# A graph network of four layers on one core: layer 2's last lower knot read from a node table, layer 1's sums kept by feature

## The chip, the cores and the metric

The kernel runs on one core of a Trainium2 chip. The metric is the device time of one execution in microseconds (us), as the median of several runs. Engines: PE is the matrix engine (PEld its weight loads), DVE the vector engine, ACT the scalar engine, POOL GpSimd, SP the engine whose queue issues most DMAs.

## The reference

There are 12,500 nodes with 32 features, and 400,000 edges (`src`, `dst`; `dst` sorted). Four graph layers follow one another, each as `x = layernorm(x + layer(x))`: layer 0 attention, layer 1 an edge network in both directions, layer 2 a spline convolution, layer 3 a mean of neighbours. Layer 2 gives each edge two coordinates; each has five knots, and a hat function that is non-zero on at most two of them:

```
out[src] += sum over k0, k1 of hat0[k0] * hat1[k1] * x[dst] @ weight[k1 * 5 + k0]   # 32 -> 32
out = out / max(degree(src), 1) + x @ root_weight + bias
```

The five hat values of a coordinate sum to 1. Layer 1 computes, for an edge and for its reverse, `relu(x_f @ A + x_p @ B + attr @ C + b)`, sums these 64 values over the edges of a node, and sends the sums and the degree through small matrices.

## The kernel before

Edges are sorted into 944 chunks (`CHX`) of 512, four per partition (`TPC`), so that the edges of a chunk share one block of 128 destination nodes; there are 98 blocks. A stage is a `Block` in which each engine runs its own program over all chunks, written out by `staggered`: in every turn of the loop each engine does its steps for chunks that lie some lags apart, in the order listed. All waits are on semaphores. f32 matmuls go as two instructions each, transposes and bf16 matmuls as one.

The stages that matter here, by time: the flow stage of layer 1 (L1445 to L1491), the backward sums `fb` (`collect_by_feature`, L1284), the node stage of layer 1 (L1554 to L1607), and layer 2's messages (L1614 to L1810), then `pb`, which sums the messages.

**Layer 2's messages.** `read_nodes` (L1748) reads the features of each edge's destination: a one-hot matrix of the chunk times the block's rows of `X_parts`, three bf16 parts of 32 columns each, 12 matmuls into `ps_g`. DVE's `spread_low` (L1773) multiplies them by the five lower hats: `U` for knots 0 to 3 (128 columns an edge) and `U_last` for knot 4. `turn_U` (L1739) transposes both (4 and 1 transposes) into `ps_lo` and `ps_hi`. ACT's `keep_UT` (L1708) copies them to `U_lo` and `U_hi`. `by_weights` (L1728) multiplies by the weights, f32, 160 columns: for each of four edges one matmul with `w_lo` (L1733) and one with `w_hi` (L1735) into `ps_v`. DVE's `weigh` (L1786, instruction L1789) multiplies the five results by the upper hats, and `add_pairs`, `add_fours` and `message` add them up. POOL's `places` and ACT's `hats` prepare the hat values; SP loads the edge record and the one-hots; ACT's queue stores the message. The orders, each with its lag in chunks:

```
staggered(act, (4, store), (0, hats), (1, keep_UT), chunks=CHX)
staggered(pe, (2, by_weights), (1, turn_U), (0, read_nodes), chunks=CHX)
staggered(dve, (3, add_fours), (0, spread_low), (3, message), (2, weigh), (2, add_pairs), chunks=CHX)
```

`ps_v` has two buffers, `ps_g`, `ps_lo` and `ps_hi` one each. Every buffer that a DMA fills has four places (`RING`).

**Layer 1.** In the flow stage `sum_up` (L1456) multiplies the one-hots `on` (as weights, 128 columns) by `H` (65 moving columns), and `add` (L1487) adds a 128x65 result to `acc`. `fb` does the same for the reversed edges with `H` as weights, into `back_T` by feature; it zeroes `back_T` first (L1330). The node stage takes the source degree out of `back_T` by 98 tiny matmuls (L1557), turns `acc` block by block (L1565), adds it to `back_T` (`hT`, L1599), and runs three matrices (L1571, L1578, L1585).

Of the kernel before, what the change touches and what calls it, by code (L numbers as in the profile page):

```python
# [14 lines left out]
P = 128  # L15
# [38 lines left out]
def build(nc, t):  # L54

    with ExitStack() as top:
# [42 lines left out]
        acc = sbuf(top, "acc", [P, NB, HW])  # L99
# [28 lines left out]
        def add_to_block(b, width, sums):  # L128
            a = acc[:, bass.ds(b, 1), 0:width].rearrange("p o f -> p (o f)")
            return nc.vector.tensor_tensor(a, a, sums, ALU.add)  # L130

# [4 lines left out]
        def by_node_again(name, sums, width):  # L136

            with ExitStack() as ctx:
                ps_b = [psum(ctx, f"ps_back_{name}{k}", 512) for k in range(2)]
                back_ok, kept_ok = sem(ctx, f"{name}_back"), sem(ctx, f"{name}_kept")  # L140
                with nc.Block() as block:
# [11 lines left out]
                    def _(act):  # L153
                        for k in range(NS):
                            act.wait_ge(back_ok, k + 1)
                            act.copy(acc[:, k * GB:(k + 1) * GB, 0:width],
# [416 lines left out]
        with ExitStack() as ctx:  # L573
# [3 lines left out]
            with nc.Block() as block:  # L577
# [5 lines left out]
                def _(dve):  # L583
                    dve.memset(s_max[:], -BIG)
                    dve.memset(acc[:], 0.0)
# [466 lines left out]
        by_node_again("k0", sums_T, SW)  # L1052
        weighted.close()
        layer0.close()
        sort.close()
        layer1 = top.enter_context(ExitStack())
        flow_parts = sbuf(layer1, "flow_parts", [P, NB, 3, 2 * FH], BF16)
        with ExitStack() as ctx:
# [10 lines left out]
            with nc.Block() as block:  # L1069
# [37 lines left out]
                def _(dve):  # L1107
# [3 lines left out]
                    dve.tensor_scalar(small[:, 0, :], acc[:, :, D], 1e-30, None, ALU.max).then_inc(step, 1)  # L1111
                    dve.wait_ge(step, 1)
                    dve.reciprocal(small[:, 1, :], small[:, 0, :]).then_inc(step, 1)
                    dve.wait_ge(step, 2)
                    dve.tensor_tensor(tmp[:], acc[:, :, 0:D], small[:, 1, :].unsqueeze(2).to_broadcast([P, NB, D]),
                                      ALU.mult).then_inc(step, 1)
                    dve.wait_ge(step, 3)
                    dve.tensor_tensor(X[:], X[:], tmp[:], ALU.add).then_inc(step, 1)
                    dve.wait_ge(step, 4)
                    layernorm_dve(dve, tmp[:], small, step, 4, root_ok, root_from)  # L1120
                    dve.sem_inc(x_ok, 1)
                    dve.memset(acc[:], 0.0)
# [161 lines left out]
        def collect_by_feature(name, source, idx_table, rel, blk, width, sums):  # L1284

            with ExitStack() as ctx:
# [6 lines left out]
                with nc.Block() as block:  # L1293
# [35 lines left out]
                    def _(dve):  # L1329
                        dve.memset(sums[:], 0.0)  # L1330
# [18 lines left out]
        with ExitStack() as ctx:  # L1349
# [19 lines left out]
            with nc.Block() as block:  # L1369
# [61 lines left out]
                def _(pe):  # L1431
# [24 lines left out]
                    def sum_up(c, u, r):  # L1456
# [3 lines left out]
                        for j in range(TPC):  # L1460
                            last = pe.matmul(ps_s[r % 2][:, 0:HW], on[:, r, j, :], H[:, r, 0, j, :],
                                             start=j == 0, stop=j == TPC - 1)
# [512 lines left out]
def reused(c, ring=RING):  # L1975

    return not isinstance(c, int) or c >= ring
# [55 lines left out]
```

## Time and profile before

| | |
|---|---|
| median of 3 runs | 23,324.85 us (23,309.7 to 23,332.37) |
| the profiled execution's own time | 23,319.64 us |
| its span, first to last instruction | 23,317.9 us |
| granted PE clock, mean of the span | 0.798 of 2.4 GHz |
| busy: PE, DVE, POOL, ACT | 18,866.5, 15,263.8, 10,555.8, 6,205.9 us |

Stages follow each other with a barrier between them, so each has its own bound; a share over the whole span mixes them.

### The profile page before, as it was taken

The numbers are of one execution on the slowest core, as the hardware profiler recorded it, in microseconds if no ns is written. First come the engines' busy times: TensorE is split into PE (matmuls) and PEld (weight loads), VectorE is DVE, ScalarE is ACT, GpSimd is POOL, SyncE is SP. The second block draws the span as 40 slices with busy tenths as digits, with TensorE's granted clock in tenths as the row PEclk, the third lists the DMA queues.
The fourth block names the chain that finished last, engine by engine and source line by source line (L and its number), as shares of the span: only waits on it lengthen the run. The fifth ranks groups of instructions, "written<-read, shape, count | busy, mean of one in ns | idle before, by whom it ended". The sixth has DMA issues, their size and how long they took to land. (4 is left out here: it accounts for less than half of the span.)

```text
span 23317.9 us, 674776 instructions
## 1 busy us (share of the span) xinstructions
PE 18866.5 (81%) x173936; PEld 16079.9 (69%) x173937; DVE 15263.8 (65%) x37526; ACT 6205.9 (27%) x21497; POOL 10555.8 (45%) x12591
## 2 busy tenths in 40 slices
PE   9888888778877779988899998778888887778533
PEld 9777777756667767767677776668888885555322
DVE  7666666655578888865555556646666666656665
ACT  0111111122235532224433331113333331124211
POOL 0677777744444456610033336722222227720375
PEclk9555555555579999989999999979999999965555
DMA  2011111022244454444477774322222221122223
GB/s 114 24 26 26 26 26 26 24 62 64 64 104 133 133 123 125 126 105 183 183 228 228 228 225 119 102 49 68 68 68 68 68 68 47 49 49 83 75 70 57
DMA packets 2158237, 2162.98 MB, mean 93 GB/s; under 512 B 365594, under 2 KB 1863514, under 8 KB 2150490
## 3 DMA queue, kind: packets, MB, share of 16 engines
q1 hardware_dynamic: 1634906, 1330.94, 18.5%
q0 software_dynamic: 387328, 769.26, 14.3%
q10 hardware_dynamic: 135936, 61.93, 0.9%
q8 instruction: 37, 0.61, 0.0%
q14 instruction: 30, 0.25, 0.0%
HBM read 1330.55 MB, written 830.18 MB: 93 GB/s over the span
## 5 line engine op out<-in xcount | busy, mean ns | idle before, releaser
L447 POOL DMA_INDIRECT edges_a<-rec_s,slot x3136 | 3048.1, 972 | 1576.0 <-issue 1537.2
L1400 POOL DMA_INDIRECT rows<-flow_src,idx x944 | 891.5, 944 | 3095.3 <-ACT idx L1410 3076.8
L1733 PE MATMUL ps_v<-w_lo,U_lo 128*128 128x160 f32 x7552 | 1741.6, 312 | 573.6 <-ACT U_hi L1712 573.6
L499 PE MATMUL ps_l<-places,onT_s 98*128 98x98 f32 x6272 | 1927.3, 452 | 0.0
L1237 POOL DMA_INDIRECT rows_xd<-x_src,idx_xd x944 | 1007.1, 1067 | 1626.4 <-ACT idx_xd L1247 1415.2
L499 PEld LDWEIGHTS ps_l<-places,onT_s 98*128 98x128 f32 x6272 | 1718.3, 335 | 33.2 <-issue 0.2
L1733 PEld LDWEIGHTS ps_v<-w_lo,U_lo 128*128 128x128 f32 x7552 | 1204.5, 190 | 670.1 <-ACT U_hi L1712 670.1
L1735 PE MATMUL ps_v<-w_hi,U_hi 128*128 128x160 f32 x7552 | 1643.2, 299 | 0.0
L1781 DVE TENSOR_TENSOR U<-hat,ps_g 128x512 f32<-128x512 f32 x944 | 648.7, 687 | 1213.0 <-PE ps_g L1757 1210.9
L818 PE MATMUL ps_s_sa<-ident,rows_sa 128*128 128x128 f32 x7552 | 1137.5, 296 | 375.2 <-DVE s_max L869 301.4
L646 POOL DMA_INDIRECT rec_sb<-edges_a,idx_sb x944 | 889.5, 942 | 1112.4 <-ACT src_rel L660 728.9
L1686 POOL TENSOR_TENSOR apart<-place,knots 128x40 f32<-128x40 f32 x944 | 239.7, 254 | 2523.7 <-DVE msg L1808 2523.3
L775 POOL DMA_INDIRECT rows_sa<-s_src_rows,idx_sa x944 | 889.6, 942 | 1010.6 <-DVE idx_sa L608 569.7
L546 DVE TENSOR_TENSOR picked<-ps_l,on_src_s 128x392 f32<-128x392 f32 x784 | 443.8, 566 | 1338.7 <-PE ps_l L501 1338.7
L1485 DVE TENSOR_TENSOR pre<-ps_h,rows 128x512 f32<-128x512 f32 x944 | 652.5, 691 | 996.9 <-PE ps_h L1451 975.5
L818 PEld LDWEIGHTS ps_s_sa<-ident,rows_sa 128*128 128x128 f32 x7552 | 958.6, 198 | 448.9 <-DVE s_max L869 314.7
L927 POOL DMA_INDIRECT rows_e<-s_src_rows,idx_e x944 | 1021.1, 1082 | 532.2 <-issue 353.3
L1322 PE MATMUL ps_s_pb<-on_pb,rows_pb 128*32 128x128 f32 x7552 | 960.7, 273 | 343.5 <-DMA rows_pb<-spline_msgs,idx_pb 284.1
L1735 PEld LDWEIGHTS ps_v<-w_hi,U_hi 128*128 128x128 f32 x7552 | 1231.5, 190 | 0.0
L1322 PE MATMUL ps_s_fb<-on_fb,rows_fb 128*65 128x128 f32 x7552 | 980.9, 276 | 297.2 <-DMA rows_fb<-flow_back,idx_fb 237.4
L1260 PE MATMUL ps_s_xd<-rows_xd,on_xd 128*128 128x96 bf16 x3776 | 461.3, 273 | 898.5 <-DMA rows_xd<-x_src,idx_xd 839.3
L967 PE MATMUL ps_s_e<-on_e,H_e 128*33 128x128 f32 x7552 | 1018.6, 279 | 159.2 <-DVE sums_T L134 122.1
(281 smaller groups left out, 50455.7 us busy)
## 6 DMA issues: line engine op xcount, KB each, us to landing
flow_src<-rows_fs SPq DMA_DIRECT2D x944, 256.0 KB
onT<-dst_one_hots SPq DMA_DIRECT2D x1888, 128.0 KB
flow_back<-H SPq DMA_DIRECT2D x944, 130.0 KB
dst_one_hots<-onT_sa SPq DMA_DIRECT2D x944, 128.0 KB
onT_e<-dst_one_hots SPq DMA_DIRECT2D x944, 128.0 KB
rec<-edges_a SPq DMA_DIRECT2D x1888, 64.0 KB
x_src<-rows_xs SPq DMA_DIRECT2D x944, 96.0 KB
s_src_rows<-rows_sb SPq DMA_DIRECT2D x944, 66.0 KB
```

Source lines behind the costliest of these rows:

```text
L447: pool.indirect_dma_start(rows_a, bass.IndirectOffsetOnAxis(ap=slot[:, r, j:j + 1], axis=0), rec[:, r, j, :], None).then_inc(scattered[r], 16)
L499: pe.matmul(ps_l[r % 2][:, j * NB:(j + 1) * NB], onT[:, r % RING, j * P:(j + 1) * P], before, start=True, stop=False)
L646: pool.indirect_dma_start(rec[:, r].rearrange("p j w -> p (j w)"), None, edges_a, bass.IndirectOffsetOnAxis(ap=idx[:, r, :], axis=0)).then ...
L775: pool.indirect_dma_start(rows[:, r].rearrange("p j w -> p (j w)"), None, s_src_rows, bass.IndirectOffsetOnAxis(ap=idx[:, r, :], axis=0)). ...
L818: last = pe.matmul(ps_s[r % 2][:, j * P:(j + 1) * P], rows[:, r, j, D:D + 1].to_broadcast([P, P]), ident[:], start=True, stop=True)
L927: pool.indirect_dma_start(rows[:, r].rearrange("p j w -> p (j w)"), None, s_src_rows, bass.IndirectOffsetOnAxis(ap=idx[:, r, :], axis=0)). ...
L967: last = pe.matmul(ps_s[r % 2][0:D + 1, 0:P], H[:, r % RING, j, :], on[:, r, j, :], start=j == 0, stop=j == TPC - 1)
L1237: pool.indirect_dma_start(rows[:, r].rearrange("p j w -> p (j w)"), None, source, bass.IndirectOffsetOnAxis(ap=idx[:, r, :], axis=0)).then ...
L1322: last = pe.matmul(ps_s[r % 2][0:width, 0:P], rows[:, r, j, :], on[:, r, j, :], start=j == 0, stop=j == TPC - 1)
L1400: pool.indirect_dma_start(rows[:, r, :], None, flow_src, bass.IndirectOffsetOnAxis(ap=idx[:, r, :], axis=0)).then_inc(rows_in[r], 16)
L1733: pe.matmul(o, U_lo[:, r % 2, j * P:(j + 1) * P], w_lo[:].rearrange("k a o -> k (a o)"), start=True, stop=False)
L1735: last = pe.matmul(o, U_hi[:, r % 2, :], w_hi[:, j, :, :].rearrange("k a o -> k (a o)"), start=False, stop=True)
```

## The change

Layer 2 uses that the hats sum to 1. With `W4` the weights of lower knot 4, the lower sum is `x @ W4 + sum over k0 < 4 of hat0[k0] * x @ (W[k0] - W4)`. The term `x @ W4` doesn't depend on the edge's coordinates: a new stage computes it for each node, and keeps it beside the features in `node_table`, 192 columns a part, three bf16 parts. `read_nodes` reads all 192 columns straight into `ps_v`, and `by_weights` adds to them by accumulation; `U_last`, `ps_hi`, `U_hi` and `w_hi` go. The same is done for the upper knots: weights less those of the last, whose hat is 1.

```
@@ -L2 table stage, new@@
+ node_table = sbuf(spline_in, "node_table", [P, NB, 3, UW], BF16)   # UW = D + KS * D = 192, LK = 4
+ # SP: 9 loads of weight pieces. PE, per step of 7 blocks (14 steps): turn X, then
+     matmul(ps_m[:, q*VW : q*VW + KS*D], xT[:, (k-1) % 2, q*P:(q+1)*P], w_last)   # waits part_ok 5*(k-2)+2
+ # DVE: wait w_in; three subtractions of weights; x_rest = X; split(x_rest -> node_table[:, :, k, 0:D])
+ # DVE, per step, 7 x 160 columns: copy to part 0, subtract, copy to part 1, subtract, copy to part 2
@@ -L2 messages@@
- rings of RING (4), staggered(..., ring=RING)
+ rings of DEEP (8), staggered(..., ring=DEEP)
 def read_nodes(c, u, r):
     load_blocks(pe, blk_a, c, r)
-    if c >= 1: pe.wait_ge(U_ok, c * 2)
+    pe.wait_ge(VB_ok, c + 1)
     pe.wait_ge(onT_in[r], ...)
     b = block_of(pe, r)
     for j in range(TPC):
         for k in range(3):
-            pe.matmul(ps_g[:, j*D:(j+1)*D], onT[:, r, j*P:(j+1)*P], X_parts[b, k], start=k == 0, stop=k == 2)
+            pe.matmul(ps_v[r % 2][:, j*VW:j*VW + UW], onT[:, r, j*P:(j+1)*P], node_table[b, k],
+                      start=j % 2 == 0 and k == 0, stop=True)
 def by_weights(c, u, r):
     pe.wait_ge(UT_ok, c + 1)
-    pe.wait_ge(VB_ok, c + 1)
     for j in range(TPC):
-        pe.matmul(o, U_lo[:, r % 2, j*P:(j+1)*P], w_lo, start=True, stop=False)
-        pe.matmul(o, U_hi[:, r % 2, :], w_hi[:, j], start=False, stop=True)
+        pe.matmul(ps_v[r % 2][:, j*VW + D:j*VW + UW], U_lo[:, r % 2, j*P:(j+1)*P], w_d, start=False, stop=True)
 def turn_U(c, u, r):
-    pe.wait_ge(U_ok, c * 2 + 2); pe.wait_ge(UT_ok, c)
-    4 transposes into ps_lo, 1 into ps_hi
+    pe.wait_ge(U_ok, c + 1)
+    4 transposes into ps_lo[r % 2]
- staggered(pe, (2, by_weights), (1, turn_U), (0, read_nodes), chunks=CHX)
+ staggered(pe, (0, read_nodes), (1, by_weights), (0, turn_U), chunks=CHX, ring=DEEP)
- staggered(act, (4, store), (0, hats), (1, keep_UT), chunks=CHX)
+ staggered(act, (5, store), (0, hats), (2, keep_UT), chunks=CHX, ring=DEEP)
- staggered(dve, (3, add_fours), (0, spread_low), (3, message), (2, weigh), (2, add_pairs), chunks=CHX)
+ staggered(dve, (0, spread_low), (1, weigh), (1, add_pairs), (1, add_fours), (1, message), chunks=CHX,
+           ring=DEEP)
- # POOL places: wait msg_ok for chunk c - RING; knots and apart 5 wide
+ # POOL places: wait msg_ok for chunk c - DEEP; knots and apart 4 wide; hat[..., 4] set to 1 once
@@ -flow stage of layer 1@@
-            pe.matmul(ps_s[r % 2][:, 0:HW], on[:, r, j, :], H[:, r, 0, j, :], ...)
+            pe.matmul(ps_s[r % 2][0:HW, 0:P], H[:, r, 0, j, :], on[:, r, j, :], ...)
+ dve.memset(flow_sums[:], 0.0)          # 65 x 12544, at the start
-    add_to_block(block_of(dve, r), HW, ps_s[r % 2][:, 0:HW])
+    add_by_feature(flow_sums, block_of(dve, r), ps_s[r % 2][0:HW, 0:P])
@@ -after it@@
- dve.tensor_copy(deg_dst[:], acc[:, :, FH])
+ 98 matmuls as L1557 on flow_sums, then a DVE copy to deg_dst
- collect_by_feature("fb", ..., back_T)
+ collect_by_feature("fb", ..., flow_sums, fresh=False)     # adds to the same sums, no memset
@@ -node stage of layer 1@@
-  turn(pe, ps_t, acc[:, k*GB:(k+1)*GB, :], HW)              # and DVE's hT = ps_t + back_T
-  pe.matmul(ps_f[0:FH, a:z], w_f2[:], hT[:, (k-1) % 2, a:z], ...)
+  pe.matmul(ps_f[0:FH, a:z], w_f2[:], h[:, a:z], ...)       # h: flow_sums of the step's blocks
@@ -layer 0's end, layer 2's end@@
- acc, its memsets and add_to_block
+ by_node_again writes to a table given to it; layer 0's x + sums / denominator in a block of its own (4 DVE steps)
```

## Rows read from the trace of the kernel before

**Rows 1.** Windows: length, busy PE, PEld, DVE, ACT, POOL, clock, DMA share, GB/s:

```profile
11620.00:14086.00 2466.00, 2441.44 (x21677) 1875.81 (x21678) 1383.28 (x2827) 920.36 (x2830) 891.54 (x944) 1.00 0.79 227
14120.00:15370.00 1250.00, 971.52 (x7489) 798.51 (x7488) 851.52 (x1872) 177.81 (x929) 937.53 (x934) 1.00 0.43 100
15610.00:19270.00 3660.00, 3087.91 (x31072) 2980.95 (x31071) 2386.92 (x5645) 1240.72 (x3766) 854.95 (x2822) 1.00 0.23 67
21870.00:23200.00 1330.00, 456.93 (x3740) 273.02 (x3740) 829.61 (x1872) 178.99 (x936) 999.50 (x937) 0.50 0.32 69
```

**Rows 2.** Groups by line, layer 2 messages: count, busy us, mean ns, idle us before:

```profile
L1789 DVE TENSOR_TENSOR V<-ps_v,hat 128x640 f32<-128x640 f32 x944 | 770.3, 816 | 1.8 <-PE ps_v L1735 1.8
...
L1781 DVE TENSOR_TENSOR U<-hat,ps_g 128x512 f32<-128x512 f32 x944 | 648.7, 687 | 1213.0 <-PE ps_g L1757 1210.9 <-ACT hat L1705 2.1
...
L1711 ACT COPY U_lo<-ps_lo 128x512 f32<-128x512 f32 x944 | 552.5, 585 | 1157.3 <-PE ps_hi L1746 1157.3
...
L1796 DVE TENSOR_TENSOR pairs<-V 128x256 f32<-128x256 f32 x944 | 401.0, 425 | 32.1
...
L1801 DVE TENSOR_TENSOR fours<-pairs 128x128 f32<-128x128 f32 x944 | 275.6, 292 | 32.4
...
L1808 DVE TENSOR_TENSOR msg<-fours,V 128x128 f32<-128x128 f32 x944 | 267.9, 284 | 0.4
```

**Rows 3.** Timeline, layer 2 message loop, one chunk: start us, duration us:

```profile
17000.61 0.54 PE L1733 MATMUL ps_v<-w_lo,U_lo 128*128 128x160 f32 x2 [0.61 <-ACT U_hi L1712]
...
17001.26 0.44 PE L1733 MATMUL ps_v<-w_lo,U_lo 128*128 128x160 f32 x2
...
17002.89 0.60 PE L1744 MATMUL ps_lo<-ident,U 128*128 128x128 f32 x4
...
17003.44 0.45 PE L1757 MATMUL ps_g<-X_parts,onT 128*128 x12
...
17004.04 0.69 DVE L1781 TENSOR_TENSOR U<-hat,ps_g 128x512 f32<-128x512 f32 x1 [1.28 <-PE ps_g L1757]
...
17004.50 0.54 PE L1733 MATMUL ps_v<-w_lo,U_lo 128*128 128x160 f32 x2 [0.61 <-ACT U_hi L1712]
```

**Rows 4.** Timeline of the table read in the emit stage of layer 1:

```profile
11199.77 0.75 DVE L170 TENSOR_SCALAR onT_fs<-ps_i_fs,node_id 128x512 bf16<-128x512 f32 x1 [0.47 <-PE ps_i_fs L164]
...
11201.08 0.98 PE L1181 MATMUL ps_x_fs<-flow_parts,onT_fs 128*128 x12 [0.16 <-issue]
```

**Rows 5.** Timeline of one chunk of layer 1's flow stage:

```profile
12003.24 0.83 PE L1451 MATMUL ps_h<-flow_parts,onT 128*128 x12
...
12003.91 0.28 PE L1439 MATMUL ps_t<-ident,rec 128*128 128x128 f32 x1
...
12004.03 1.00 PE L1461 MATMUL ps_s<-H,on 128*128 128x65 f32 x8
...
12004.87 1.08 PE L1445 MATMUL ps_h<-w_c,recT 128*128 128x512 f32 x2
```

**Rows 6.** Timeline, layer 1's node stage: degree matmuls, first blocks:

```profile
15372.95 41.33 PE L1557 MATMUL ps_deg<-ident,back_T 1*128 1x1 f32 x196 [3.55 <-PEq L74]
...
15417.15 1.75 PE L1048 MATMUL ps_t<-ident,acc 128*65 128x128 f32 x7 [1.18 <-DVE hT L1599]
```

**Rows 7.** Timeline, three-part split of node products, two steps:

```profile
10199.15 1.08 DVE L1127 CAST flow_parts<-ps_m 128x896 bf16<-128x896 f32 x1
...
10204.65 1.08 DVE L1127 CAST flow_parts<-ps_m 128x896 bf16<-128x896 f32 x1
```

**Rows 8.** Timeline ahead of the layer 2 message loop and its start:

```profile
15586.97 3.43 DVE L1038 TENSOR_TENSOR X<-X,small 128x3136 f32<-128x3136 f32 x1
...
15606.88 0.69 PE L1757 MATMUL ps_g<-X_parts,onT 128*128 x12 [35.81 <-DVE X_parts L182]
...
15612.16 0.74 PE L1735 MATMUL ps_v<-w_hi,U_hi 128*128 128x160 f32 x2
...
15613.23 0.74 PE L1735 MATMUL ps_v<-w_hi,U_hi 128*128 128x160 f32 x2
```

More of the change, by code:

```diff
@@ L1049, in turn, with _ @@
             return last
-        by_node_again("k0", sums_T, SW)
+        with ExitStack() as ctx:
+            sums = sbuf(ctx, "sums_n", [P, NB, SW])
+            by_node_again("k0", sums_T, SW, sums)
+            step = sem(ctx, "k0_step")
+            with nc.Block() as block:
+                @block.vector
+                def _(dve):
+                    dve.tensor_scalar(sums[:, :, D], sums[:, :, D], 1e-30, None, ALU.max).then_inc(step, 1)
+                    dve.wait_ge(step, 1)
+                    dve.reciprocal(sums[:, :, D], sums[:, :, D]).then_inc(step, 1)
+                    dve.wait_ge(step, 2)
+                    dve.tensor_tensor(sums[:, :, 0:D], sums[:, :, 0:D], sums[:, :, D:].to_broadcast([P, NB, D]),
+                                      ALU.mult).then_inc(step, 1)
+                    dve.wait_ge(step, 3)
+                    dve.tensor_tensor(X[:], X[:], sums[:, :, 0:D], ALU.add)
+        clear_semaphores()
         weighted.close()
@@ L1109, in _ @@
                     dve.memset(xT[D:D + 1, :, :], 1.0).then_inc(one_ok, 1)
[L1111 to L1120, printed above, removed]
+                    layernorm_dve(dve, tmp[:], small, step, 0, root_ok, root_from)
                     dve.sem_inc(x_ok, 1)
-                    dve.memset(acc[:], 0.0)
                     for k in range(NS):
@@ L1329, in _ @@
                     def _(dve):
-                        dve.memset(sums[:], 0.0)
+                        if fresh:
+                            dve.memset(sums[:], 0.0)
                         dve.sem_inc(added, 2)
@@ L1495, in build, with degrees, _ @@
         layer1.close()
+        def degrees(pe, out):
+            for b in range(NB):
+                last = pe.matmul(out[:, b:b + 1], flow_sums[FH:HW, b, :], ident[FH:HW, FH:HW], start=True, stop=True)
+            return last
         with ExitStack() as ctx:
+            ps_d = psum(ctx, "ps_deg_dst", 512)
+            deg_ok = sem(ctx, "deg_ok")
             with nc.Block() as block:
+                @block.tensor
+                def _(pe):
+                    degrees(pe, ps_d).then_inc(deg_ok, 1)
                 @block.vector
                 def _(dve):
-                    dve.tensor_copy(deg_dst[:], acc[:, :, FH])
-        backward = top.enter_context(ExitStack())
-        back_T = sbuf(backward, "back_T", [HW, NB, P])
-        collect_by_feature("fb", flow_back, idx_ba, src_rel, blk_b, HW, back_T)
+                    dve.wait_ge(deg_ok, 1)
+                    dve.tensor_copy(deg_dst[:], ps_d[:, 0:NB])
+        clear_semaphores()
+        collect_by_feature("fb", flow_back, idx_ba, src_rel, blk_b, HW, flow_sums, False)
         with ExitStack() as ctx:
```

287 lines of the change are left out of this document (157 added, 130 removed).

## The prediction

> **What bounds the kernel now.** I read the windows view first [rows 1], since shares of the whole span mix stages. Its four rows are the flow stage of layer 1, the backward sums, layer 2's messages and layer 3's sums. The flow stage has PE busy for 2,441 of 2,466 us, so what is added to its matmuls there is paid in full. In layer 2's messages PE is busy for 84%, at the full clock of 2.4 GHz, DVE for 65%, DMA for 23%.
>
> The timeline then shows one chunk of that loop [rows 3]. It repeats after 3.89 us (17000.61 to 17004.50), and 944 of them make 3,670 us. PE goes through eight f32 instruction pairs of 160 columns, 0.27 us each (six of them from 17001.26 to 17002.89); five transposes, 0.11 each (17002.89 to 17003.44); and twelve short reads. Then it is idle for 0.61 us until ACT has copied `U_hi`. So the loop is PE's own 3.28 us and one exposed trip through ACT: the transposes of a chunk stand right ahead of the matmuls that need them. DVE waits 1.28 us in each chunk for the reads [rows 2, 3]: it is not the bound.
>
> **The new loop, part by part.** All in us after the start of a chunk's first read.
>
> The read grows from 32 to 192 columns. No row has 192 bf16 columns. The nearest below is 128 columns at 0.056 each (twelve from 12003.24 to 12003.91 [rows 5]); above is the 0.136 of one 160-column f32 instruction [rows 3]. The first is nearer in kind, and its time follows the columns: 192/128 x 0.056 = 0.084. Where the reads start from an idle PE, the registers of the second and third part are worked out between them: twelve then last 0.98 instead of 0.83 [rows 4, 5], 0.07 more for each of two. The wider reads hide some of that; I take 0.08. Read: 12 x 0.084 + 0.08 = 1.09.
>
> The f32 matmuls are halved: 4 x 0.27 = 1.09, so 1.09 goes. A weight load of f32 behind a short bf16 matmul shows by some 0.02. Four transposes take 0.44 instead of 0.55.
>
> PE alone would need 1.09 + 1.11 + 0.44 = 2.64. But the read of chunk t now writes `ps_v`, of which there are two. PE's order is read(t), by_weights(t-1), turn(t), read(t+1); and read(t+1) needs the buffer of chunk t-1, whose matmuls stand just ahead of it. So after by_weights(t-1) has ended, PE can only do four transposes, while DVE must do all of `weigh`. Chain: reads 1.09, load 0.02, matmuls to the start of the last instruction 7 x 0.136 = 0.95, its duration 0.30 (0.43 for a pair less 0.136 [rows 3]), signal 0.06, `weigh` 0.82 [rows 2], signal and issue of the next read 0.17. The signals: from the end of the last read to the start of U, with two register steps on the way, 0.15 go by (17003.89 to 17004.04 [rows 3]). `weigh` waits for one semaphore alone, so 0.06 of that; the read has its block register behind the wait, so 0.17. The read's upper end is 0.56: from the end of DVE's comparison (11200.52) to a read that it releases (11201.08 [rows 4]), with a load of block numbers in between. Such a load comes once in 4 chunks, a loop's end once in 8, and both are issued after the transposes, under `weigh`; what sticks out I put at 0.05 a chunk. The lower end of both together is 0.1. Sum: 1.09 + 0.02 + 0.95 + 0.30 + 0.06 + 0.82 + 0.17 + 0.05 = 3.46. With the signals at their lower end and nothing sticking out 3.28, with 0.15 and 0.56 for them 3.94. Reads at their upper end of 0.136 would add another 0.5, but that row is f32.
>
> What else must fit into 3.46: DVE does U (0.69), V (0.82), pairs, fours and msg (0.43, 0.29, 0.28 [rows 2]), now each on the one before, with about 0.35 of waits: 2.86. U starts about 0.4 after the last read is issued, and ends before by_weights(t-1) does, so `weigh` isn't late for it and the transposes start at once. ACT's copy of 0.59 [rows 2] starts after the transposes and is needed only after the next reads: 0.8 spare. `U_last` and `U_hi`, 0.28 and 0.27, leave engines that wait anyway: nothing. The deeper rings and the shorter POOL and ACT operations: nothing, as no load was waited for. SP still issues two loads a chunk, over 57 instead of 49 GB/s of record and one-hots. POOL's three small operations, held back until now by the message of the chunk before, run ahead. **Loop: 944 x (3.46 - 3.89) = -406.**
>
> **The table stage, new.** Its form is that of layer 1's node products: five DVE operations on each step, 5.50 us from one first copy to the next for 896 elements a partition [rows 7]. Here they are 1,120: x 1.25 = 6.9; PE's part of a step at half clock (14 f32 instructions of 160 columns at 0.27, as 15612.16 to 15613.23 has four in 1.07 [rows 8], is 3.8) lies under the last three. 14 x 6.9 = 97. Ahead of it, nine weight loads and three subtractions, 9, and the split of X, which moves here from the message stage. That stage had 16.5 us from the layernorm's end to its first read [rows 8]; new are 97 + 9 + 14 of split + 6 of stage ends and first loads = 126. **+110**; ends 75 (if the three copies run at the double rate that the copy of X has) and 130.
>
> **Flow stage.** `sum_up` now has 65 columns of weights and 128 moving, f32. Its eight instructions took 0.84 (12004.03 to 12004.87 [rows 5]), bound by the 128-column weight loads; now by the moving columns, as the transposes with 0.11 each: 0.87. 944 x 0.03 = **+28**; ends 0 and 80. DVE's add grows by 0.07, in a gap. The zeroing of the sums (10.5) moves here from the backward stage: 0 in all.
>
> **Degree of the destination**: 196 instructions as in [rows 6], +41, and the backward sums then start at a clock of 1.2 GHz, by my estimate for some 20 us more, at up to half speed: +10 (ends 0 and 20). **+51**. **Node stage**: 14 turns of 1.75 less and their DVE sum [rows 6]; the matrices stay in the line, and some waits of theirs come out from under the turns: 24 less a few, **-20**. Layer 0's end in a block of its own, less one memset: **0**.
>
> **Sum:** -406 + 110 + 28 + 51 - 20 = **-237**. The profiled execution took 23,319.6 (span 23,317.9, and 1.7 around it): 23,083. The median of the runs is 5 above it, so I give 23,085. About 0.2%, 47 us, is what a measurement of this kernel can tell from no change.
>
> **Rivals.**
> *The clock* (slower). PE's share in the loop falls from 84% to 76%, with a gap of some 0.8 us in each chunk. Layer 3's sums, PE busy for 34%, ran at 0.50, the backward sums with 78% at 1.00 [rows 1]; matmul pairs at half clock are 0.53 apart instead of 0.27 [rows 8]. If PE fell to 1.2 GHz in the loop, reads and matmuls would double to 2.0 and 2.2 and the cycle be 5.5: 944 x (5.5 - 3.89) = +1,520, with +169 around it about 25,010. It decides from the point where 13% of the chunks run so: (3.71 - 3.46) / (5.5 - 3.46), 3.71 being the cycle at which the loop's gain pays the +169. Against it: the backward sums, with a gap in each chunk too. Chance 0.05.
> The Trainium skill, "TensorE: Matmul & The Clock Gate", section "A second HAM failure mode: psum-queue depth-cycling", says that a kernel which cycles through PSUM buffers with small idles between its groups swings between both clocks; by it the time would lie between 23,085 and 25,010. This trace, which cycles two buffers in the backward sums at a clock of 1.00, disagrees so far.
>
> *A longer turn-round* (about the same). If `weigh` starts later than the end of the matmuls, or the read's issue costs the 0.5 us of its upper end in each chunk, the cycle is 3.6 to 3.94, and the time 23,220 to 23,540. Chance 0.12, a third of it still faster by 0.2%.
>
> *Bound by PE alone* (faster). If the wait for `ps_v` hid under other work, 2.9 to 3.25: 22,560 to 22,890. The order written out speaks against it: 0.03.
>
> *The change doesn't do what it says*: the second matmul of each pair would still be in the trace. The diff has one: 0.01.
>
> **Chances.** The forecast, cycle 3.3 to 3.6: 0.79, all of it faster. With a third of the longer turn-round and the PE case: faster 0.86. Same 0.05, slower 0.09. The range takes the cycle from 3.28 to 3.62 and the table's ends: 22,890 to 23,240.
>
> **What would show it.** L1735's group is gone; the group of reads has 12 a chunk, 0.084 apart; PE's wait before them is named as DVE's V, some 0.7 to 0.8 us; DVE's wait for reads shrinks to about 0.3; the chunk repeats after 3.4 to 3.5. The table stage takes about 120 us. The flow stage's length grows by under 40. Wrong would be: a wait of PE on ACT's copy (then the order, not `weigh`, is the turn-round), a granted clock under 0.95 in the loop, or reads over 0.1 apart.

## The result, and the profile after

The changed kernel takes 22,966.5 us (median of 4 runs, 22,959.4 to 22,974.9), against 23,321.9 for the kernel before on the same chip (4 runs, 23,309.7 to 23,332.4): ratio 0.9848, 95% interval 0.9833 to 0.9864. The forecast of 23,085 had the sign and the range right (22,890 to 23,240), but was too small by a third: it said -237 for the profiled execution, and span against span the change is -344.7 (23,317.9 to 22,973.2).

The two traces, cut at the first instruction of each stage on PE (of the flow stage, the first product with `w_c`) and the last addition of each stage on DVE:

| stretch | before, us | change | forecast |
|---|---|---|---|
| up to the flow stage | 11,626.6 | -1.4 | 0 |
| flow stage | 2,465.1 | -15.3 | +28 |
| last flow add to first backward sum | 18.4 | +28.7 | +41 |
| backward sums | 1,259.7 | +11.9 | +10 |
| node stage | 220.5 | -21.7 | -20 |
| layernorm's end to the first read of layer 2 | 16.5 | +105.5 | +110 |
| layer 2's message loop | 3,674.9 | -464.4 | -406 |
| after the loop | 4,036.1 | +12.1 | 0 |

So one stage, the loop of layer 2, made the gain. The windows view of the changed kernel (length; busy time of PE, PEld, DVE, ACT, POOL; clock, DMA share, GB/s), over the stretches that answer to the first three of [rows 1], and then four short ones: the degree of the destination, the first 3 and the next 20 us of the backward sums, and the table stage:

```profile
11620.00:14070.00 2450.00, 2420.03 (x21683) 1852.35 (x21684) 1452.90 (x2830) 922.09 (x2830) 908.21 (x944) 1.00 0.80 228
14130.00:15385.00 1255.00, 972.22 (x7471) 797.66 (x7469) 841.90 (x1867) 178.18 (x931) 951.27 (x937) 1.00 0.41 99
15720.00:18920.00 3200.00, 2650.48 (x22618) 2346.79 (x22617) 2376.37 (x4711) 1069.59 (x2822) 695.63 (x2815) 1.00 0.26 77
...
14077.00:14122.00 45.00, 40.10 (x193) 40.01 (x193) 2.15 (x4) 0.84 (x8) 2.15 (x3) 0.51 0.01 4
14122.00:14125.00 3.00, 2.87 (x14) 2.90 (x15) 0.70 (x2) 0.19 (x1) 2.39 (x3) 0.50 0.40 107
14125.00:14145.00 20.00, 15.61 (x123) 13.36 (x122) 13.51 (x31) 2.87 (x15) 15.73 (x15) 0.98 0.36 94
15600.00:15714.00 114.00, 75.75 (x280) 61.79 (x280) 106.61 (x78) 10.74 (x12) 0.56 (x3) 0.50 0.01 3
```

Layer 2's loop (third row) kept its clock of 1.00. PE's share in it is 83% (2,650 of 3,200), hardly less than the 84% of before, where the prediction had 76%. The last row is the new table stage, with DVE busy for 106.6 of 114 us and PE at half clock under it.

The groups of layer 2's loop, with what ended the idle time ahead of each:

```profile
L1803 PE MATMUL ps_v<-w_d,U_lo 128*128 128x160 f32 x7552 | 1208.6, 303 | 0.7 <-ACT U_lo L1774 0.7
L1795 PE MATMUL ps_v<-node_table,onT 128*128 x11328 | 1181.4, 248 | 560.1 <-DVE V L1837 549.5 <-DMA onT<-dst_one_hots 10.6
...
L1837 DVE TENSOR_TENSOR V<-ps_v,hat 128x640 f32<-128x640 f32 x944 | 778.5, 825 | 290.3 <-PE ps_v L1803 290.3
L1831 DVE TENSOR_TENSOR U<-hat,ps_v 128x512 f32<-128x512 f32 x944 | 649.6, 688 | 317.8 <-PE ps_v L1795 317.8
L1811 PE MATMUL ps_lo<-ident,U 128*128 128x128 f32 x3776 | 574.1, 275 | 0.8 <-DVE U L1831 0.8
```

The second group of products is gone, the wait for `U_hi` with it (573.6 us in the kernel before), and PE waits for DVE's `V` instead: 549.5 us, 0.58 a chunk. U's wait for reads fell from 1,210.9 [rows 2] to 317.8. Against [rows 2] DVE's own durations hardly moved: V 816 to 825 ns, U 687 to 688.

The timeline of the changed kernel, in order of time: the start of the flow stage, one chunk of it, the degree of the destination, the table stage with two of its fourteen steps, the first read, and one chunk of layer 2's loop.

```profile
11621.84 13.31 POOL L1402 DMA_INDIRECT rows<-flow_src,idx  x1 [1524.57 <-ACT idx L1412]
11623.28 10.51 DVE L1473 MEMSET flow_sums<- 65x12544 f32 x1 [2.56 <-issue]
...
11638.98 1.94 PE L1463 MATMUL ps_s<-on,H 128*65 128x128 f32 x8 [7.19 <-ACT H L1424]
...
12003.37 1.04 PE L1463 MATMUL ps_s<-on,H 128*65 128x128 f32 x8
...
12004.24 1.02 PE L1447 MATMUL ps_h<-w_c,recT 128*128 128x512 f32 x2
...
12005.10 0.83 PE L1453 MATMUL ps_h<-flow_parts,onT 128*128 x12
...
14076.54 40.56 PE L1503 MATMUL ps_deg_dst<-ident,flow_sums 1*128 1x1 f32 x196 [2.04 <-PEq L74]
14122.13 5.49 PE L1323 MATMUL ps_s_fb<-on_fb,rows_fb 128*65 128x128 f32 x32 [5.03 <-DMA rows_fb<-flow_back,idx_fb]
...
15589.07 3.42 DVE L1032 TENSOR_TENSOR X<-X,small 128x3136 f32<-128x3136 f32 x1
...
15641.56 1.32 DVE L1682 CAST node_table<-ps_m_u 128x1120 bf16<-128x1120 f32 x1 [0.18 <-PE ps_m_u L1663]
...
15648.50 1.32 DVE L1682 CAST node_table<-ps_m_u 128x1120 bf16<-128x1120 f32 x1 [0.18 <-PE ps_m_u L1663]
...
15714.54 2.10 PE L1795 MATMUL ps_v<-node_table,onT 128*128 x12 [10.62 <-DMA onT<-dst_one_hots]
...
17003.58 1.25 PE L1795 MATMUL ps_v<-node_table,onT 128*128 x12 [0.58 <-DVE V L1837]
...
17004.66 1.28 PE L1803 MATMUL ps_v<-w_d,U_lo 128*128 128x160 f32 x8
...
17004.98 0.69 DVE L1831 TENSOR_TENSOR U<-hat,ps_v 128x512 f32<-128x512 f32 x1 [0.32 <-PE ps_v L1795]
...
17005.78 0.60 PE L1811 MATMUL ps_lo<-ident,U 128*128 128x128 f32 x4
...
17005.98 0.82 DVE L1837 TENSOR_TENSOR V<-ps_v,hat 128x640 f32<-128x640 f32 x1 [0.31 <-PE ps_v L1803]
...
17006.96 0.38 PE L1795 MATMUL ps_v<-node_table,onT 128*128 x2 [0.58 <-DVE V L1837]
```

The last six rows are a ring, and every step of it can be read off: reads 17003.58 to 17004.66, 1.08; products until DVE starts V at 17005.98, 1.32; V 0.82, to 17006.80; next read at 17006.96, 0.16. Sum 3.38, and 3.395 as the mean over the loop (the products of the first chunk start at 15,720.2 us, those of the last at 18,921.5). V(t) must be weighed before the read of t+2 may overwrite its accumulators, and the products of t stand behind the read of t+1.

Between the two traces a chunk lost 0.51 us, 3.89 to 3.38. PE's own part fell from 3.28 to 2.80, its wait from 0.61 to 0.58 and now for another engine. So nearly all of the gain is work that PE no longer does. The change also brought a new order of steps and rings of eight; no run has these alone, so how much of the gain would have come without them, or they without the table, isn't known.

### The profile page after: what moved, and what is told of

It reads as the page before. It is cut to its first block and busy times, and to the rows that moved or that the text cites. A ratio compares the mean times of both kernels' runs of the same rounds, so it can differ in the third digit from the quotient of the medians.

```text
span 22973.2 us, 652862 instructions
## 1 busy us (share of the span) xinstructions
PE 18509.5 (81%) x165832; PEld 15510.0 (68%) x165833; DVE 15395.3 (67%) x36639; ACT 6049.4 (26%) x20567; POOL 10433.5 (45%) x12591
## 5 line engine op out<-in xcount | busy, mean ns | idle before, releaser
L1795 PE MATMUL ps_v<-node_table,onT 128*128 x11328 | 1181.4, 248 | 560.1 <-DVE V L1837 549.5
L1795 PEld LDWEIGHTS ps_v<-node_table,onT 128*128 128x128 bf16 x11328 | 912.8, 97 | 838.6 <-issue 779.9
L1749 POOL TENSOR_TENSOR apart<-place,knots 128x32 f32<-128x32 f32 x944 | 227.2, 241 | 2204.6 <-DVE msg L1855 2203.9
L1803 PE MATMUL ps_v<-w_d,U_lo 128*128 128x160 f32 x7552 | 1208.6, 303 | 0.7 <-ACT U_lo L1774 0.7
L1300 POOL DMA_INDIRECT rows_pb<-spline_msgs,idx_pb x944 | 996.9, 1056 | 331.1 <-issue 211.3
L165 DVE TENSOR_SCALAR onT_fs<-ps_i_fs,node_id 128x512 bf16<-128x512 f32 x944 | 709.0, 751 | 645.1 <-PE ps_i_fs L159 645.1
```

What stands on the lines that cost most here:

```text
L1300: pool.indirect_dma_start(rows[:, r].rearrange("p j w -> p (j w)"), None, source, bass.IndirectOffsetOnAxis(ap=idx[:, r, :], axis=0)).then ...
L1795: last = pe.matmul(ps_v[r % 2][:, j * VW:j * VW + UW], onT[:, r, j * P:(j + 1) * P], node_table[:, bass.ds(b, 1), k, :].rearrange("p o f - ...
L1803: last = pe.matmul(ps_v[r % 2][:, j * VW + D:j * VW + UW], U_lo[:, r % 2, j * P:(j + 1) * P], w_d[:].rearrange("k a o -> k (a o)"), start= ...
```

## The experiments

My theory after this trace: in layer 2 the **ring over the accumulators** (reads, products, `weigh`, next reads) sets the period, and layer 1 comes out even. The rivals: **VectorE's row** of instructions, each waiting for the one before, sets it (2.5 us of work a chunk); **TensorE's row** of matmuls does; or layer 1 carries a part of the gain. Ratios below are to the kernel before on the same chip, with their 95% intervals.

### The same kernel again

> The changed kernel once more, unaltered, as the measure of what differs between two executions of the same code. Expected: 22,966 us within 15 us, the layer-2 loop at 3.40 us a chunk. The two gather loops fb and pb (code that the change leaves alone in pb, and almost alone in fb) took 1,271.6 and 1,293.8 us after the change, 11.9 and 11.0 us more than before. If that is scatter of an execution, they differ here by several us; if the change causes it, they come out at 1,272 and 1,294 again within 3 us.

22,959.3 us, 0.9846 (0.9829 to 0.9862); period 3.396. The loops of `fb` and `pb` came out at 1,263.2 and 1,291.5 in this trace. Taking all thirteen traces with the new layer 1, `fb` took 1,263 to 1,278 us where the one trace of before has 1,259, and `pb`, unaltered, took 1,275 to 1,294 (before: 1,283; all from the start of the first matmul to that of the last). The +12 behind the loop is scatter. Whether some of the +12 in the backward sums belongs to the change stays open, with a single trace of before against it. The flow stage scatters as much: 2,449 to 2,465 us in the thirteen, against 2,465 before.

### Layer 1 alone

```diff
-        node_table = sbuf(spline_in, "node_table", [P, NB, 3, UW], BF16)
-        w_d = sbuf(spline_in, "w_d", [P, KS, D])
...
+        X_parts = sbuf(top, "X_parts", [P, NB, 3, D], BF16)
...
```

Against the changed kernel: the table stage and the new message stage are gone, and the message stage of the kernel before stands in their place, word for word.

> Only the layer-1 half of the change: its feature-wise sums stay, the layer-2 message stage is that of the kernel before (no node table, no weight differences). My theory, from the stretches of the two traces: layer 1 comes out even (about -1.4 in front of the flow stage, -15.3 in it, +28.7 and +11.9 in the degree stage, -21.7 in the node stage = +2.2 us), so this kernel takes 23,322 us within 25, and the whole gain belongs to layer 2. Rival: layer 1 contributes; then this kernel is faster than before by 50 us or more, or, where the longer wait ahead of the gather costs more alone, slower by 40 or more.

23,366.8 us, 1.0023 (1.0013 to 1.0032): 49 us slower than before, twice what I allowed. The stages of layer 1 were as in the changed kernel (flow -14, gap +29, backward sums +10, node stage -22), and layer 2's loop had its old period, 3.886. The loss is in layer 3, in the loop that writes `x_src`, whose code is the same in both: 944 chunks in 1,157.0 us instead of 1,114.9. The group of its id weight loads shows an idle time of which none is a wait for anyone ("issue"), here in that kernel:

```profile
L159 PEld LDWEIGHTS ps_i_xs<-identb,src_rel 128*128 x3743 | 405.2, 135 | 142.7 <-issue 132.7
```

and the timeline of one round shows where:

```profile
21206.30 0.24 PEld L159 LDWEIGHTS ps_i_xs<-identb,src_rel 128*128 x2 [0.34 <-issue]
21206.30 0.88 PE L159 MATMUL ps_i_xs<-identb,src_rel 128*128 128x128 bf16 x4
21206.76 0.23 PEld L159 LDWEIGHTS ps_i_xs<-identb,src_rel 128*128 x2 [0.23 <-issue]
```

In the middle of four like matmuls TensorE stands for 0.23 us, once in each round of four chunks. By place in the round, the chunks take 0.87, 1.11, **1.56**, 1.37 us, where the kernel before has 0.85, 1.13, 1.34, 1.40.

### The same, its loop moved in TensorE's program

```diff
+                        if name == "xs":
+                            for k in range(8):
+                                went_on(pe, pe_went_on)
                         staggered(pe, (0, spread_ids), (1, read), chunks=CHX)
```

With 8 such increments of a semaphore that nobody waits for, and with 24.

> Layer-1 half alone took 23,367 us, 49 more than the kernel before, and its trace puts 41 of them into the x_src loop of layer 3, whose code the edit does not touch: in every round of four chunks TensorE stands 0.23 us between the first two id matmuls of the third chunk, with no wait ahead of it, 236 x 0.2. This is the same kernel with 8 further semaphore instructions in TensorE's program ahead of that loop, which move the loop's code and cost under 1 us by themselves. Theory: the stop hangs on where the instructions lie; moved, it goes or falls elsewhere, and the kernel takes 23,320 (23,300 to 23,345), as much as before. Rival: the stop comes from the data or from what the edit leaves in memory; then it stays at 1.55 us for the third chunk and 23,367 in all. A move by 8 instructions may be too small to matter; the sister with 24 is for that.

> As the kernel with 8 further semaphore instructions ahead of the x_src loop, with 24. Theory (place of the instructions): the third chunk of each round falls from 1.556 back to about 1.34 us, 23,320 us in all (23,300 to 23,345). Rival (data or memory): 1.556 and 23,367.

23,334.7 us, 1.0009 (0.9999 to 1.0018), and 23,329.8 us, 1.0007 (0.9997 to 1.0016). The third chunk is back at 1.345 and 1.333 us and the loop at 1,117 and 1,116. The same group in the kernel with 24:

```profile
L159 PEld LDWEIGHTS ps_i_xs<-identb,src_rel 128*128 x3744 | 405.2, 135 | 89.6 <-issue 73.3
```

So nothing that the loop reads or computes made the stop. Eight instructions more ahead of it were enough to end it. They move the place of the loop in TensorE's program, and, by less than 1 us as estimated, the moment at which it starts. No run tells these two apart; the place is the likelier cause, since the stop came at the same instruction in round after round. What in the chip stops there these runs do not show. Without it layer 1's half costs 16 to 21 us, less than can be told from no change: the gain of the change is layer 2's.

### VectorE's order

```diff
-                    staggered(dve, (0, spread_low), (1, weigh), (1, add_pairs), (1, add_fours), (1, message), chunks=CHX,
+                    staggered(dve, (2, add_fours), (0, spread_low), (2, message), (1, weigh), (1, add_pairs), chunks=CHX,
                               ring=DEEP)
```

> The changed kernel with the order of VectorE's steps altered and nothing else: add_fours and message are moved out from between weigh and the next spread_low, so each wait on a result of the instruction just ahead is covered by other work. My theory (the ring over the accumulators binds, VectorE has 0.6 us idle a chunk): the time stays within 30 us of the changed kernel, the idle time only moves. Rival (VectorE's chain binds, its waits for its own results being part of the period): each chunk loses the some 0.1 us of those waits, so 944 x -0.1 = -95 us or more.

22,951.2 us, 0.9848 (0.9832 to 0.9865), period 3.396 as before the edit. Its chain of waits (total, times, longest), layer 2's loop:

```profile
DVE U L1831 <- PE ps_v L1795: 732.5, 940, 1.0
PE ps_v L1795 <- DVE V L1837: 557.1, 940, 0.8
```

DVE's idle time is now nearly all ahead of U (732.5 us instead of 317.8 there and 290.3 ahead of V), and PE's wait for V is what it was. VectorE's row is not what binds the changed kernel.

### Two of three parts read

```diff
-                            for k in range(3):
+                            for k in range(2):
                                 last = pe.matmul(ps_v[r % 2][:, j * VW:j * VW + UW], onT[:, r, j * P:(j + 1) * P],
```

> The changed kernel with only two of the three bf16 parts of each table row read into the accumulators: the third part of every table value is left out of what is computed, 4 of the 12 reads of a chunk fall away. My theory (the ring read, products, weigh binds): the reads are part of it at 1.08 / 13 = 0.083 us each, so the period falls by 0.33 us, 944 x 0.33 = about -315 us against the changed kernel, to 22,650 (22,600 to 22,720). Rival (VectorE's chain of instructions in order binds at 3.38): no change, within 30 us, since VectorE's work is the same.

22,615.5 us, 0.9700 (0.9684 to 0.9716); period 3.024, 0.37 less, the loop 2,857.5 us instead of 3,206.8: -349, 0.093 for each read taken out. VectorE does as much as before. PE's reads in that loop:

```profile
L1795 PE MATMUL ps_v<-node_table,onT 128*128 x7550 | 827.2, 248 | 469.5 <-DVE V L1837 469.5
```

Had VectorE's row bound the loop, nothing would have come out of the period; and TensorE's row can't bind it, since its wait for V is still there, 0.50 a chunk. What is left is the ring.

### `weigh` in two halves

```diff
                         for j in range(TPC):
+                            if j == 2:
+                                pe.wait_ge(VB_ok, c * 2 + 2)
...
-                        last.then_inc(V_ok, 1)
+                            if j % 2:
+                                last.then_inc(V_ok, 1)
...
-                        dve.wait_ge(V_ok, c + 3)
-                        dve.tensor_tensor(V[:, r % 2], v[:, :, D:UW].rearrange("p j (k o) -> p j k o", k=KS),
-                                          hat[:, r, :, 1, :].unsqueeze(3).to_broadcast([P, TPC, KS, D]),
-                                          ALU.mult).then_inc(VB_ok, 1)
+                        for h in range(2):
+                            dve.wait_ge(V_ok, c * 2 + 5 + h)
+                            e = slice(2 * h, 2 * h + 2)
+                            dve.tensor_tensor(V[:, r % 2, e], v[:, e, D:UW].rearrange("p j (k o) -> p j k o", k=KS),
+                                              hat[:, r, e, 1, :].unsqueeze(3).to_broadcast([P, 2, KS, D]),
+                                              ALU.mult).then_inc(VB_ok, 1)
```

> The changed kernel with VectorE's multiplication weigh cut into two of two edges each, so that TensorE reads the next chunk's table rows for edges 0 and 1 while VectorE still weighs edges 2 and 3. My theory: the loop's 3.38 us a chunk is a ring round one pair of accumulators (12 table reads 1.08, weight products and their transposes 1.32, weigh 0.82, signal 0.16); half of weigh leaves the ring, so the period falls to about 3.0 us, where VectorE's own instructions then bind (estimate: 2.86 of busy time a chunk plus about 0.1 for the extra instruction), 944 x -0.38 = about -360 us against the changed kernel, 22,600 (22,500 to 22,750). Rival: VectorE's chain of instructions in order is what binds already; then the extra instruction only adds some 0.06 to 0.1 us a chunk, and the kernel is slower by 60 to 95 us. Second rival: TensorE's own row of matmuls binds; then nothing changes, within 30 us.

> The kernel with weigh in two halves once more, unaltered, as the measure beside the two that build on it. Expected: 22,494 us within 15, loop period 2.90 us.

22,494.5 us, 0.9646 (0.9630 to 0.9662), just under the range given. On another chip, where the kernel before took 23,355.7 (38 us more), the same kernel took 22,543.8 us, 0.9650 (0.9637 to 0.9664): 50 us above the time expected, at the same ratio. Period 2.906, the loop 2,745.3 us, -461 for one instruction more on VectorE. The products, too, now tell of their end by halves (`if j % 2`), so the first half of `weigh` need not wait for the products of edges 2 and 3: the ring got shorter at both ends, and the gain stops where the next bound begins. It is 0.1 us a chunk more than I expected: my 2.86 for VectorE's row held 0.35 of waits, and its trace has 0.17. Its groups in the loop:

```profile
L1797 PE MATMUL ps_v<-node_table,onT 128*128 x11280 | 1180.1, 248 | 84.4 <-DVE V L1842 84.4
...
L1842 DVE TENSOR_TENSOR V<-ps_v,hat 128x320 f32<-128x320 f32 x1884 | 830.8, 482 | 0.3 <-PE ps_v L1805 0.3
L1834 DVE TENSOR_TENSOR U<-hat,ps_v 128x512 f32<-128x512 f32 x941 | 647.3, 688 | 161.0 <-PE ps_v L1797 116.6 <-issue 11.5
```

PE's wait for V fell from 549.5 to 84.4 us, and V waits for nobody. The Trainium skill says in "Perfetto Trace Analysis", section "Optimizing Scalar/DVE Operations", that where a vector engine isn't saturated but makes another engine idle, breaking up its instructions may let work complete sooner; this trace agrees: 0.49 us a chunk less, for 0.06 more of VectorE's time (830.8 us over 942 chunks is 0.88, against 0.825).

The chunks are no longer alike. By place in the round of eight they take 2.73, 2.98, 2.82, 3.09, 2.66, 2.77, 2.76, 3.46 us. The timeline of that kernel at the last of them:

```profile
16502.95 0.65 PE L1814 MATMUL ps_lo<-ident,U 128*128 128x128 f32 x4
...
16504.18 1.25 PE L1797 MATMUL ps_v<-node_table,onT 128*128 x12 [0.58 <-DVE V L1842]
```

The first half of V (0.48 long) had started before the transposes and was done by 16503.3; the read came at 16504.18. Between them lie the end of TensorE's loop and a load of four block numbers into its registers, which the trace has with 0.33 us in TensorE's instruction stream. Until now the wait for V had covered most of that.

### Both edits together

> Both edits together: weigh in two halves, and add_fours and message moved out from between weigh and spread_low. With halves alone the loop takes 2.90 us a chunk, TensorE idle for 0.09 of it in front of the table reads, VectorE for 0.17 in front of message and 0.12 in front of U. Theory A (TensorE's own row of 24 matmuls binds now, with the loading of its registers in every fourth chunk): within 30 us of halves, 22,494. Theory B (VectorE binds now, its waits for its own results being part of it): the 0.17 us go, up to -150 us, 22,340 to 22,440.

22,526.9 us, 0.9663 (0.9647 to 0.9679), 32 above halves alone, where theory A had allowed 30; the loop takes 2,769.2 us, 24 more. The gain of theory B did not come. But this doesn't speak for A either: the edit put another instruction into the ring, and the next runs show what binds. The timeline, VectorE, of one chunk of that kernel:

```profile
16601.29 0.69 DVE L1834 TENSOR_TENSOR U<-hat,ps_v 128x512 f32<-128x512 f32 x1 [0.37 <-PE ps_v L1797]
16601.90 0.28 DVE L1860 TENSOR_TENSOR msg<-fours,V 128x128 f32<-128x128 f32 x1
...
16602.10 0.88 DVE L1842 TENSOR_TENSOR V<-ps_v,hat 128x320 f32<-128x320 f32 x2
```

`msg` stands between U and V now, and so in the ring: V starts 0.2 later, the read after it too, and U waits for the read. The steady chunk is 2.85 instead of 2.76.

### Halves, and two of three parts

> weigh in two halves, and only two of the three bf16 parts of each table row read (the third part is left out of what is computed): 4 matmuls of TensorE's 24 a chunk fall away, VectorE's work stays. Theory A (TensorE's row of matmuls binds in halves): the whole of the reads' 4 x 0.09 = 0.35 us goes, loop 2.90 to about 2.55, -330 us. Theory B (VectorE, 2.58 of busy time and about 0.2 of waits for its own results, is right behind): the period stops at about 2.75 us, -140 us (-80 to -180), 22,350. I expect B.

22,487.2 us, 0.9626 (0.9611 to 0.9640), period 2.848: 4 of 24 matmuls away and only 0.06 us a chunk gained, less than theory B's 0.15. Against halves on the same chip (22,543.8) that is -57 us, outside B's -80 to -180 too. VectorE in that kernel:

```profile
16602.66 0.69 DVE L1834 TENSOR_TENSOR U<-hat,ps_v 128x512 f32<-128x512 f32 x1
16603.26 0.88 DVE L1842 TENSOR_TENSOR V<-ps_v,hat 128x320 f32<-128x320 f32 x2
...
16605.42 0.69 DVE L1834 TENSOR_TENSOR U<-hat,ps_v 128x512 f32<-128x512 f32 x1
```

From U to U it takes 2.76 us without a wait for another engine, in this kernel and in the steady chunks of halves alike. With `weigh` in halves VectorE's row is the bound, and TensorE's late chunks (3.45 and 3.08 here too) come on top, because VectorE has no slack to catch up with. Theory A falls. B had the row right and left out the late chunks.

### Halves, and the block numbers loaded earlier

```diff
                     def read_nodes(c, u, r):
-                        load_blocks(pe, blk_a, c, r)
+                        if isinstance(c, int) and c == 0:
+                            load_blocks(pe, blk_a, c, r)
...
                     def turn_U(c, u, r):
+                        if r % QUAD == QUAD - 1:
+                            load_blocks(pe, blk_a, c + 1, 0)
                         pe.wait_ge(U_ok, c + 1)
```

> weigh in two halves, and TensorE's load of the four block registers moved from in front of the table reads (every fourth chunk) to in front of its wait for U in the chunk before. In the trace of halves the chunk that begins a round of eight comes 0.7 us late and the one in the middle of it 0.3: the load takes 0.33 us in TensorE's instruction stream and about as much passes until the next instruction, between the last transpose and the first read. My theory: TensorE is what binds in halves, so what is taken off its stream shows; where U is not yet ready the load costs nothing: gain between 0.2 and 0.6 us for every eight chunks, 118 x 0.4 = about -45 us, 22,450 (22,420 to 22,480). Rival (VectorE's row binds in halves, TensorE's late chunk is caught up): no change, within 15 us of halves.

22,477.3 us, 0.9621 (0.9608 to 0.9635), against 0.9650 for halves on the same chip; medians of five runs 66 us apart, their ranges (22,469 to 22,482 and 22,537 to 22,555) far from each other. The loop is 2,690.3 us instead of 2,746.0. Another 11 us come from the loop that writes `x_src`, whose code is the same: 1,105 us in this kernel and in the last one below, 1,116 to 1,118 in the others with the changed layer 2. The chunk at the round's end fell from 3.46 to 2.94 us, the one in its middle from 3.09 to 2.76; the first rose from 2.73 to 3.03, which leaves 0.47 of the 0.2 to 0.6 expected for eight chunks. That TensorE binds was the wrong reason (VectorE's row does, at 2.76), that the late chunks come on top of it the right one. The timeline of PE in a steady stretch of it:

```profile
16604.60 0.66 PE L1817 MATMUL ps_lo<-ident,U 128*128 128x128 f32 x4
16605.10 1.27 PE L1798 MATMUL ps_v<-node_table,onT 128*128 x12
16606.20 1.28 PE L1806 MATMUL ps_v<-w_d,U_lo 128*128 128x160 f32 x8
16607.35 0.66 PE L1817 MATMUL ps_lo<-ident,U 128*128 128x128 f32 x4
```

It repeats after 2.75 (16604.60 to 16607.35), and no row has a wait. So this view alone can't tell whether TensorE or VectorE binds here; the run above, which took four matmuls away and kept 2.76, and the next one can.

### And the last addition on GpSimd

```diff
+                    def message(c, u, r):
+                        pool.wait_ge(fours_ok, c + 1)
+                        went_on(pool, pool_went_on)
+                        pool.wait_ge(kept[r], came(u, 1, DEEP))
+                        pool.tensor_tensor(msg[:, r], fours[:, r % 2], V[:, r % 2, :, LK, :], ALU.add).then_inc(msg_ok, 1)
+                    staggered(pool, (0, places), (5, message), chunks=CHX, ring=DEEP)
...
                     def weigh(c, u, r):
+                        if not isinstance(c, int) or c >= 2:
+                            dve.wait_ge(msg_ok, c - 1)
```

> The kernel with weigh in halves and the early register load, and the last addition of a message (message, 0.29 us on VectorE, 0.10 to 0.15 of wait and issue ahead of it) given to GpSimd, which has 1.73 us idle a chunk. In the trace of that kernel VectorE runs U, two halves of V, pairs, fours, msg without a gap in the steady chunks, 2.756 us each: it binds. Theory: its row falls by about 0.4, and TensorE's own row is next (12 reads 1.06 to 1.11, 8 products 1.09, 4 transposes 0.50 to 0.55: 2.65 to 2.75), so the steady chunk comes to about 2.70 and the kernel gains 40 to 130 us against that one (22,477 on a chip where the kernel before took 23,356; ratio 0.9621): ratio 0.958 (0.956 to 0.961). Rival: VectorE was not what binds, or GpSimd's addition slows VectorE's instructions (V and U longer than 0.48 and 0.69): ratio 0.962 or above.

22,297.4 us, 0.9558 (0.9545 to 0.9571), the fastest of all: about 4.4% under the kernel before and 2.9% under the changed one (0.9558 / 0.9848 = 0.9706). It went a little past the expected 0.956 to 0.961. The loop takes 2,534.1 us, 2.68 a chunk, and 2.64 in the steady ones. Its groups:

```profile
L1812 PE MATMUL ps_v<-w_d,U_lo 128*128 128x160 f32 x7542 | 1206.2, 303 | 0.0
L1804 PE MATMUL ps_v<-node_table,onT 128*128 x11322 | 1184.5, 248 | 3.3
...
L1855 DVE TENSOR_TENSOR V<-ps_v,hat 128x320 f32<-128x320 f32 x1884 | 837.9, 486 | 0.2
L1844 DVE TENSOR_TENSOR U<-hat,ps_v 128x512 f32<-128x512 f32 x944 | 649.8, 688 | 384.5 <-PE ps_v L1804 258.9 <-ACT hat L1774 125.6
...
L1758 POOL TENSOR_TENSOR msg<-fours,V 128x128 f32<-128x128 f32 x942 | 428.0, 454 | 956.2 <-DVE fours L1866 956.2
```

Now PE waits for nobody (busy for 2,525.9 of 2,530 us in this stretch) and VectorE waits for PE: this is PE alone, for which the prediction had worked out 2.64. The Trainium skill warns in the same section of "Perfetto Trace Analysis" that work moved between GpSimd and VectorE might not help, as they share an SBUF read port. Here `msg` takes 454 ns on GpSimd instead of 292, while VectorE's V went from 482 to 486 and U stayed at 688: it helped, since what it freed on VectorE outweighed both.

## Why the prediction was right, and where it was off

**The ring was right, and its terms within 0.03.** The trace has reads 1.08 (forecast 1.09), products with load and signal 1.32 (0.02 + 0.95 + 0.30 + 0.06 = 1.33), V 0.82, turn-round 0.16 (0.17). The one term that was far off for its size is what sticks out of the register loads and the loop's end: 0.05 forecast, 0.017 measured (mean 3.395 less a steady 3.378). Three terms 0.01 too high and this one 0.03 make 0.065, and 944 chunks make that 61 us, half of the whole error of 108; the flow stage below is most of the rest. The experiments show the mechanism: four reads less shorten the period by their whole length (-0.37), `weigh` in halves by 0.49, to where the next bound begins, and reordering VectorE pays nothing. PE's wait was put at 0.7 to 0.8 and is 0.58 ahead of the matmuls, 0.81 ahead of their weight loads.

**The table stage was right**, +105.5 for +110. A step takes 6.94 us (15641.56 to 15648.50) for 6.9, all DVE, as layer 1's split scaled by 1.25 had said [rows 7]; none of the step's copies ran at a double rate (1.32 for each of the five operations).

**The flow stage failed, +28 forecast and -15 measured.** The step: "eight instructions took 0.84 ...; now ... 0.87". They do: 12003.37 to 12004.24. But the sum stopped there, as if the rest of the chunk didn't depend on what ran ahead of it. The pair of L1447 behind them now lasts 0.86 to the next read (12004.24 to 12005.10); before it was 0.91 (12004.87 to 12005.78), and over the stage the mean of one fell from 621 to 596 ns, 0.05 a pair. 0.03 - 0.05 a chunk, times 944, is -19. Where exactly the pair gets shorter was not tested alone; what changed ahead of it are the weight loads, of 65 instead of 128 columns, and the matmuls, of 128 instead of 65.

**The zeroing of the sums** stands in this stage now, and costs time in it. The kernel before:

```profile
11633.29 1.00 PE L1461 MATMUL ps_s<-H,on 128*128 128x65 f32 x8
...
14096.37 10.51 DVE L1330 MEMSET back_T<- 65x12544 f32 x1 [2.94 <-issue]
```

In the changed kernel VectorE zeroes `flow_sums` from 11623.28 on, and GpSimd's first gather, 0.95 us otherwise, takes 13.31 and ends only after it (13.36 under the zeroing of the kernel before). VectorE's first one-hots wait for the end of the zeroing too. The first sums come 13.8 us after the stage's first product instead of 6.7, and chunk 20 is reached after 67.5 us instead of 58.3 (66.6 to 67.9 in all thirteen traces). From chunk 20 to chunk 930 the stage gains 24.7, so that -15 is left. The forecast's "0 in all" was about right, but its two places are not in one row of the table: with the 10.5 moved, the forecasts read +38 for the flow stage and +31 for the stretch behind it, and the flow stage missed by more than the table shows.

**The degree of the destination**, +51 forecast, +40.6 measured (28.7 and 11.9). It was 41 for the instructions, and they take 40.6. The stretch is longer by only 28.7, since the 10.5 of zeroing left it, and 1.4 of other starts. The clock had been estimated to stay low for some 20 us after the sums start, +10. By the windows view above it was back within some 3 (0.50 up to 14125, 0.98 from there), and in the kernel before the sums start at 0.50 too (14110 to 14113, 1.00 from 14115). So that term was nothing: what it compared with had it as well. The +12 in the sums grows little by little over the stage, and has another cause or none. **The node stage**: -21.7 for -20.

**The rivals.** The clock stayed at 1.00 in layer 2's loop with 0.58 us of idle time in each chunk and two accumulator buffers in turn. The swing between both clocks that the Trainium skill reports of one kernel in "TensorE: Matmul & The Clock Gate", section "A second HAM failure mode: psum-queue depth-cycling", which the prediction weighed, did not come here. The longer turn-round did not come. The bound by PE alone, given 3 in 100 because of the order written out, did not come in this kernel, and the last one reached it with `weigh` in halves and VectorE relieved. Two sums of the prediction are slightly off: the clock rival would decide from 12% of the chunks, not 13 (0.25 / 2.04), and the range, by its own terms, is 22,880 to 23,255; neither touches the result.

## What to carry to other kernels

Where an accumulator is handed back by one large instruction of another engine, that instruction's whole length stands in the ring; cut it in two, let the producer announce each half, and let the first half release the first half of the buffer. After each such gain look again at what binds: here it went from the ring to VectorE's row to TensorE's row, and the loop's end and register loads, nearly free as long as a wait covered them, showed once it did not: moving the loads gave back 0.5 us in every eight chunks. When a term is put on an instruction group, go on to the start of the next group: what follows may take back what the group lost. When a term is put on the clock, look whether the kernel before has it too.

## What the hardware showed that was not expected

A loop on TensorE whose code and data are unaltered ran 42 us longer (1,157.0 instead of 1,114.9) in one kernel, with a stop of 0.23 us at one instruction of each round, and lost the stop when 8 or 24 instructions were put ahead of it. Two other kernels had the same loop 11 us shorter than their neighbours. An edit in one layer can so move the time of another by 0.2%. Such a difference should be looked for stage by stage before it is put down to the edit.

An indirect DMA that GpSimd issued while VectorE was zeroing a large buffer (10.51 us) took 13.3 to 13.4 us instead of some 0.95, in three stages of each kernel. A zeroing at the start of a stage so holds up the stage's first gather as well.
